# Two loads of x moved to GpSimd's queue, and constant fills moved to VectorE

## What was changed

GpSimd keeps only the fill of `warm`, then issues the loads of chunks 2 and 3 of x, then makes the identity and the masks as before. The other five fills are VectorE's first instructions, ahead of `center`. SyncE no longer issues chunks 2 and 3; its other loads keep their order. A semaphore of its own tells TensorE of `warm`, and the counts of the semaphore of the constants fall by one.

```diff
--- before.py
+++ after.py
@@ -218,7 +218,7 @@
         gate_loaded, up_loaded, down_loaded = sem("gate_loaded"), sem("up_loaded"), sem("down_loaded")
         stored, last_stored = sem("stored"), sem("last_stored")
 
-        consts = sem("consts")
+        warm_done, consts = sem("warm_done"), sem("consts")
         w_diff, w_summed, b_scaled = sem("w_diff"), sem("w_summed"), sem("b_scaled")
         w_off_done, w_shifted, centered = sem("w_off_done"), sem("w_shifted"), sem("centered")
         c_scaled, masks_scaled = sem("c_scaled"), sem("masks_scaled")
@@ -295,7 +295,7 @@
 
             load_x(0)
             sp.dma_start(b_col[:], bkv[0, D:2 * D].rearrange("(p o) -> p o", o=1)).then_inc(attn_params_loaded, 16)
-            for u in range(2, 6):
+            for u in range(3, 6):
                 load_x(u)
             sp.dma_start(gate_i[:], w_gate.rearrange("(t p) d -> p t d", p=P)).then_inc(gate_loaded, 16)
             sp.dma_start(up_i[:], w_up.rearrange("(t p) d -> p t d", p=P)).then_inc(up_loaded, 16)
@@ -317,13 +317,10 @@
         @block.gpsimd
         def _(pool):
             g = nc.gpsimd
-            g.memset(warm[:], 2.0 / P).then_inc(consts, 1)
-            g.memset(ident[:], 0.0).then_inc(consts, 1)
-            g.memset(mask_m[:], 1.0).then_inc(consts, 1)
-            g.memset(mask_n[:], 1.0).then_inc(consts, 1)
-            g.memset(neg_half[:], -0.5).then_inc(consts, 1)
-            g.memset(pad_col[:], PAD).then_inc(consts, 1)
-            pool.wait_ge(consts, 6)
+            g.memset(warm[:], 2.0 / P).then_inc(warm_done, 1)
+            for n in UNITS[2]:
+                pool.dma_start(X[:, n, 0:D], x_rows[:, :, n, :]).then_inc(x_loaded[2], 16)
+            pool.wait_ge(consts, 5)
             g.affine_select(out=ident[:], in_=ident[:], compare_op=ALU.not_equal, fill=1.0, base=0,
                             pattern=[[-1, P]], channel_multiplier=1).then_inc(consts, 1)
 
@@ -557,7 +554,7 @@
                     s.activation(w_rows[i][:], w_rows[i][:], ACT.Identity, bias=w_off[i][:, 0:1]).then_inc(w_shifted, 1)
 
             def scale_masks():
-                act.wait_ge(consts, 9)
+                act.wait_ge(consts, 8)
                 act.wait_ge(c_scaled, 1)
                 s.activation(mask_m[:], mask_m[:], ACT.Identity, scale=neg_c[:, 0:1]).then_inc(masks_scaled, 1)
                 s.activation(mask_n[:], mask_n[:], ACT.Identity, scale=neg_c[:, 0:1]).then_inc(masks_scaled, 1)
@@ -575,7 +572,7 @@
             act.dma_start(eta_col[:], eta.partition_broadcast(P)).then_inc(eta_loaded, 16)
             act.dma_start(w_rows[0][:], w0).then_inc(attn_params_loaded, 16)
             act.dma_start(w_rows[1][:], wkv[D:2 * D, :]).then_inc(attn_params_loaded, 16)
-            act.wait_ge(consts, 6)
+            act.wait_ge(consts, 5)
             s.activation(table_probe[:], neg_half[:], ACT.Silu)
             scale_masks()
             evict_xt(0)
@@ -839,8 +836,15 @@
         def _(dve):
             v = nc.vector
 
+            def fill_consts():
+                v.memset(neg_half[:], -0.5).then_inc(consts, 1)
+                v.memset(ident[:], 0.0).then_inc(consts, 1)
+                v.memset(mask_m[:], 1.0).then_inc(consts, 1)
+                v.memset(mask_n[:], 1.0).then_inc(consts, 1)
+                v.memset(pad_col[:], PAD).then_inc(consts, 1)
+
             def make_center():
-                dve.wait_ge(consts, 7)
+                dve.wait_ge(consts, 6)
                 v.tensor_scalar(center[:], ident[:], 1.0 / D, None, ALU.subtract).then_inc(centered, 1)
                 for j in range(GC):
                     v.tensor_copy(ps_y[j][:, 1, 0:1], pad_col[:]).then_inc(padded_y, 1)
@@ -972,6 +976,7 @@
                     v.scalar_tensor_tensor(out=X[:, n, 0:D], in0=down_rows(c, i), scalar=rstd[4][:, n:n + 1],
                                            in1=X[:, n, 0:D], op0=ALU.mult, op1=ALU.add).then_inc(out_done, 1)
 
+            fill_consts()
             make_center()
             x_stats(0)
             x_mean_var(0)
@@ -1363,7 +1368,7 @@
             def x_transposed(u):
                 xn_written(pe, u)
                 if u == 0:
-                    pe.wait_ge(consts, 7)
+                    pe.wait_ge(consts, 6)
                 reached(pe, nsq_done, before_in_bank(u))
                 for j in pairs(u):
                     last = nc.tensor.transpose(tgn(u)[:, j, :], xn[u][:, j, :], ident[:])
@@ -1426,7 +1431,7 @@
                     last = nc.tensor.transpose(to, xn3[c][:, i, :], ident[:])
                 last.then_inc(xn3_psum, 1)
 
-            pe.wait_ge(consts, 1)
+            pe.wait_ge(warm_done, 1)
             keep_warm(11)
             x_transposed(0)
             keep_warm(1)
```

## What the kernel has to compute

```python
def attention(x, W0, Wkv, bkv, eta):             # x: (16, 256, 128)
    v = einsum('bsd,ed->bse', x, Wkv[d:]) + bkv[d:]
    def step(W, (xt, vt)):                       # one of 256 steps in sequence
        y = xt @ W.T
        gW = 2 / (b * d) * ((y - vt).T @ xt)
        return W - eta * gW, y
    ...                                          # scan over the steps, from W0
def ffn(x, w_gate, w_up, w_down):                # int32 weights, scaled by 1/127
    return (silu(x @ wg.T) * (x @ wu.T)) @ wd.T  # 128 -> 384 -> 128
x = x + layernorm(attention(layernorm(x), ...))
x = x + layernorm(ffn(layernorm(x), ...))
```

## Baseline

| | |
|---|---|
| time, median of 3 runs | 126.36 us (126.33 to 126.39) |
| profiled execution | 126.3 us, span 124.6 us, granted clock 1.0 |
| TensorE busy | 117.9 us, 95% of the span |
| ScalarE busy | 99.8 us, 80% |
| VectorE busy | 96.0 us, 77% |
| GpSimd busy | 71.3 us, 57% |
| chain that ended last | TensorE 88%, DMA 3%, ScalarE 2%, SyncE's queue 2%, VectorE 1% |

### Profiler output for the unedited kernel

The page is one execution under the profiler, slowest core; times in us unless marked ns, Lnnn a source line. Parts: engine busy times, 40 slices in busy tenths (PEclk is TensorE's granted clock), DMA queues, the critical chain, the costliest instruction groups (busy, mean ns, idle before and its releaser), DMA issues.

```text
span 124.6 us, 3655 instructions
## 1 busy us (share of the span) xinstructions
PE 117.9 (95%) x1066; PEld 115.6 (93%) x1066; DVE 96.0 (77%) x391; ACT 99.8 (80%) x434; POOL 71.3 (57%) x131
## 2 busy tenths in 40 slices
PE   6979999999999999999999999999999999999960
PEld 6958999999999999999999999999999999888950
DVE  1599899989999788686898579675976887767840
ACT  0679979999998898999897778888688878897740
POOL 5448968877588449746646178624364434274260
PEclk9999999999999999999999999999999999999999
DMA  1456433300000011001001101000110101101112
GB/s 31 114 149 196 114 101 104 100 11 3 0 3 0 18 30 39 6 6 42 0 24 26 42 0 47 3 21 21 40 28 21 42 5 45 25 18 32 30 50 65
DMA packets 10242, 5.14 MB, mean 41 GB/s; under 512 B 880, under 2 KB 10224, under 8 KB 10224
## 3 DMA queue, kind: packets, MB, share of 16 engines
q1 hardware_dynamic: 9384, 4.59, 13.4%
q10 hardware_dynamic: 840, 0.33, 1.1%
HBM read 2.82 MB, written 2.10 MB: 39 GB/s over the span
## 4 chain that ended last, share of the span: by engine, by line
PE 88%; DMA 3%; ACT 2%; SPq 2%; DVE 1%; issue 1%; POOLq 0%; POOL 0%
PE ps_down L1358 16%; PE ps_ffn L1341 9%; PE ps_ffn L1343 8%; PE ps_y L1303 6%; PE ps_chain L1311 6%; PE ps_y L1315 6%; PE ps_tgn L1375 5%; PE ps_pq L1413 5%; PE ps_tgn L1382 5%; PE ps_pq L1391 4%; PE ps_ffn L1426 3%; PE ps_pq L1405 3%; PE ps_pq L1398 3%; DMA X<-L_attn_x_dram 3%; PE ps_tgn L1369 3%; SPq L294 1%
## 5 line engine op out<-in xcount | busy, mean ns | idle before, releaser
L342 POOL TENSOR_TENSOR rstd<-meansq,neg_half 128x2 f32<-128x2 f32 (+1 forms) x52 | 35.1, 679 | 41.6 <-ACT squares L475 40.9
L1358 PE MATMUL ps_down<-downT,h 128*128 128x128 f32 x174 | 24.0, 276 | 0.0
L1358 PEld LDWEIGHTS ps_down<-downT,h 128*128 128x128 f32 x174 | 21.6, 192 | 0.4 <-DVE X L972 0.3
L881 DVE SCALAR_TENSOR_TENSOR h<-ps_ffn,silu 128x256 f32<-128x256 f32 x45 | 18.6, 416 | 3.7 <-ACT silu L480 3.5
L480 ACT ACTIVATE silu<-ps_ffn 128x256 f32<-128x256 f32 x45 | 17.1, 384 | 3.6 <-PE ps_ffn L1343 2.6
L1341 PE MATMUL ps_ffn<-x3hi,gateT 128*128 128x256 f32 x45 | 15.8, 351 | 0.2 <-DVE h L881 0.2
L876 DVE SCALAR_TENSOR_TENSOR UT<-ps_chain,neg_c,UT 128x128 f32<-128x128 f32 x31 | 10.7, 346 | 5.6 <-PE ps_chain L1311 4.9
L358 POOL TENSOR_SCALAR xs<-xn 128x256 f32<-128x256 f32 (+1 forms) x17 | 13.8, 822 | 0.6 <-DVE xn L914 0.6
L348 POOL TENSOR_TENSOR rstd<-var,neg_half 128x2 f32<-128x2 f32 (+1 forms) x17 | 12.1, 714 | 3.3 <-DVE var L901 3.1
L501 ACT ACTIVATE xn<-X,shift,rstd 128x128 f32<-128x128 f32 x30 | 13.1, 493 | 0.0
L1303 PE MATMUL ps_y<-UT,TT 128*128 128x128 f32 x64 | 12.8, 282 | 0.0
(11 more groups left out here) (156 smaller groups left out, 344.6 us busy)
## 6 DMA issues: line engine op xcount, KB each, us to landing
X<-L_attn_x_dram SPq DMA_DIRECT2D x31, 64.0 KB
out_dram<-X SPq DMA_DIRECT2D x30, 64.0 KB
gate_i<-L_ffn_w_gate_dram SPq DMA_DIRECT2D x1, 192.0 KB, 3.0
up_i<-L_ffn_w_up_dram SPq DMA_DIRECT2D x1, 192.0 KB, 3.5
down_i<-L_ffn_w_down_dram SPq DMA_DIRECT2D x1, 192.0 KB, 3.7
out_dram<-X ACTq DMA_DIRECT2D x2, 64.0 KB
X<-L_attn_x_dram ACTq DMA_DIRECT2D x1, 64.0 KB
w_rows<-L_attn_W_dram ACTq DMA_DIRECT2D x1, 64.0 KB, 2.6
```

The source lines that it names most:

```text
L342: g.tensor_tensor(rstd[i][:, cols], meansq[i][:, cols], neg_half[:, js], ALU.pow).then_inc(rstd_done[i], 1)
L881: v.scalar_tensor_tensor(out=h[ffn_buffer(c)][t][:], in0=tile_bank(c, t)[:, GC:2 * GC, :], scalar=QSCALE * QSCALE * SQRT_D, in1=silu[ffn_b ...
L1358: last = mm(down_rows(c, j), h[ffn_buffer(c)][t][:, j, :], downT[:, t, :], start=(t == 0), stop=(t == HT - 1))
```

## A guess before measuring

TensorE, busy throughout 20 to 40 us, was taken to bound the kernel, its start waiting for data; 126.36 us less 0.42 us from earlier chunks 2 and 3 gave 125.94 us, predicted as 125.95 us, range 125.7 to 127.0.

## On the chip

New time over old: 0.9969, so close to no change.

The changed kernel takes 126.00 us (median of 7 runs, 125.75 to 126.03) against 126.36 us before (7 runs beside it). The ratio is 0.9969, with a 95% interval of 0.9959 to 0.9979: about 0.39 us (0.0031 of 126.36), or 0.3%, faster.

What follows compares the result with a forecast made beforehand.

Steps and rivals of the forecast that it cites:

- a lead of the start comes out at the end: TensorE, 20 to 40 us: busy all of the time, so a shift of the start comes out nearly whole.
- The sum, 0.42 us off the time: VectorE's statistics of chunks 2 and 3: start near 5.86 instead of 6.28 us, 0.42 us gained.
- The cost of an issue on GpSimd: GpSimd's loads of chunks 2 and 3: 1.1 us each, from about 1.0 us, GpSimd free at 3.2 us.
- the wait for eta: VectorE at 5.42 us: its 0.76 us wait absorbs the 0.5 us delay of chunk 0's statistics.
- The second chunk: Second GpSimd load: issued by 3.2 us, some 2.6 us under way, lands near 5.8 us.
- The step that fell short: SyncE's later loads: go out 1.3 us earlier, but no wait of the chain shows they are needed sooner.
- The fills on VectorE: Start of VectorE: the fills fall into its idle first 2.05 us and cost nothing.
- The danger named: GpSimd issues of 1.6 us or more: identity after 4.4 us, statistics slip 1.5 us, near 126.8 us; slower 0.33.

## Afterwards

### Why the prediction was right in its time and short in one step

The cause of the 0.3% is that the loads of x at the start come earlier; moving the constant fills alone brought nothing (1.0008, 0.9999 to 1.0017). The gain seems to have two parts: chunks 2 and 3 come earlier by another queue, and SyncE's queue is two loads shorter in front of what VectorE needs next. With the change as it is, the ratio to the kernel before was 0.9969 and in a repeat 0.9973. With chunks 2 and 3 on GpSimd, but SyncE's loads of chunks 4 to 9 and of the weights put back to their old times, it was 1.0001 (0.9987 to 1.0014), though chunks 2 and 3 were as early as in the repeat (statistics at 5.91 and 5.95 us). How the gain divides is not shown. The test with the old times also had 128 KB more under way. With three loads of 0.5 KB on SyncE instead, which add no such bytes and hold SyncE back a little further, the ratio was 0.9995 (0.9983 to 1.0006), yet six of eleven runs were faster than every run of the kernel before. That the first part is needed at all is argued from VectorE's order, in which the statistics of chunks 2 and 3 stand ahead of those of all later chunks; SyncE's shorter queue with chunks 2 and 3 at their old time was not tried.

- That a lead of the start comes out at the end held from the first map update on. TensorE was busy for all of 20 to 40 us in both kernels; its first map update was 0.32 us earlier, the span 0.3 us shorter, the time about 0.39 us.
- The sum, 0.42 us off the time because VectorE reaches the statistics of chunks 2 and 3 that much earlier, held in part by luck. VectorE reached them 0.58 us earlier: 0.07 us more came from an eta that landed earlier in this execution, and 0.09 us from these statistics starting before `xn` ahead of them had ended (5.70 against 5.44 + 0.35 us). TensorE's setup product `ps_y` started 0.44 us earlier (8.26 against 8.70 us), and 0.32 us of that were left at the first map update. The loss falls at about 11.3 us, where TensorE's transposes of the gate weights start only 0.26 us earlier, right behind VectorE's cast of them. What holds that cast was not tried. So a lead larger than forecast and a loss that was not forecast nearly cancel.
- The cost of an issue on GpSimd had been bounded by 0.68 and 1.53 us and put at 1.1 us; it was 0.86 us for the first and 0.61 us for the second. The first began at 1.39 us instead of 1.0 us. Both errors nearly cancel: `center` started at 3.29 us where 3.5 us had been forecast, and the wait for eta, 0.76 us before, took up the delay and still had 0.49 us left. The second chunk was under way for some 2.7 us behind its issue, where 2.6 us had been put.
- The Trainium skill ("DMA: Bandwidth & Descriptors", section SWDGE vs HWDGE vs iDMA) says that the descriptors of such a DMA are computed by GpSimd's own cores. The trace agrees as far as it goes: the two loads stand as 1.47 us on GpSimd itself, and their 0.13 MB go through a queue of the kind software_dynamic; who computes the descriptors it does not show.
- The step that fell short was the sentence that SyncE's later loads go out 1.3 us earlier but that no wait of the chain shows that they are needed sooner; it put them at nothing. The chain shows only the wait that ended last. In the kernel before, the statistics of chunks 4 and 5 started at 7.58 us with no wait shown, since VectorE was late itself; once VectorE is 0.5 us earlier they are needed near 7.0 us. With SyncE's old times VectorE stood 0.25 us for them. With SyncE held back a little further it stood 0.49 us for chunks 4 and 5 and 0.60 us for chunks 8 and 9, and in that execution a lead of 0.32 us at `ps_y` had shrunk to 0.04 us at the first map update (15.60 against 15.64 us). By these runs the forecast of the time came out because the change made these loads earlier as well; how much of the 0.39 us hangs on that stays open.
- The fills on VectorE cost nothing that can be measured, as forecast, and by themselves they bring nothing. The loads moved alone, with the fills left on GpSimd ahead of them, gave 0.9990 (0.9981 to 0.9999), a third of the gain, though both the chunks and SyncE's later loads were earlier in it. Whether the fills' move adds the rest in combination stays open: the profiled execution of the loads alone had the whole lead, and four of its eleven runs were no faster than the fastest of the kernel before.
- The danger named, an identity later than 4.4 us from slow issues on GpSimd, did not come: it was made from 2.94 us on.

### What to carry to other kernels

A wait that the chain shows can hide the waits right behind it (here 0.25 to 0.60 us for the next chunks, once the first wait was gone): before a transfer's wait is counted as gain, look up when the next consumers in order will then need their data, and whether those transfers move up too. Taking a load out of a serial issue queue can pay twice, for the load and for all behind it in that queue, and a test of one part has to hold the other still. An engine with nothing urgent to do at the start can take such loads for little, if what others wait for from it has slack (here 0.76 us behind eta).

### What the runs showed of the hardware

- Two loads of 64 KB issued by GpSimd took 0.86 and 0.61 us of the engine and landed 2.9 and 3.3 us after their issue began. SyncE's load of chunk 3 in the kernel before took 3.42 us.
- The same two loads issued 1.1 us later landed about 1.7 and 1.9 us later (3.5 and 4.1 us after their issue began), with SyncE's loads under way beside them from 2.13 us in both cases. That this is contention was not tried by itself.
- With the two loads issued behind the masks, the granted clock of TensorE fell to 0.50, its 1.2 GHz level, where TensorE had stood 0.95 and 1.53 us between 5.2 and 8.3 us. It stayed there from 8 to 14 us, and the four products of unit 2's Gram step took 1.05 us on the chain instead of 0.71 us. By 16 us it was at 1.00 again. In the kernel before, with one such wait of 0.6 us in that stretch, it stayed at 1.00. Together with the 1.2 us that VectorE's statistics of these chunks were late, the kernel lost 2.3 us.
